# Router logits computed with the token rows stationary and the gate columns moving

### Which function is being tuned?

```python
xn = layernorm(x)
x = x + attention(xn) + ffn(xn)         # attention: conv1d, 16 heads, blocks of 128 tokens

# ffn, T = 2048, H = 512, F = 800, E = 8, K = 2
logits = xt @ gate_w.T                  # [T, 8]
probs = softmax(logits)
top_vals, top_idx = top_k(probs, 2)
top_vals = top_vals / sum(top_vals)
# y = sum over the two chosen experts of top_val * w2(silu(w1 xt) * (w3 xt))
```

### What does the change do?

The transposed rows `rT` become the stationary operand and the gate's 8 columns move, so each tile's logits land straight in the bank `logits` with tokens on partitions. The copies to `lT`, the turns, their semaphores and two banks go. `logits_done` now counts tiles (16) instead of batches (4).

```diff
--- before.py
+++ after.py
@@ -724,7 +724,6 @@
     xb = sb("xb", [P, NT, DM])
 
     rT = nc.alloc_sbuf_tensor_at("rT", [P, 3, DC, P], F32, offset=t["shared_at"])
-    lT = nc.alloc_sbuf_tensor_at("lT", [NE, 2, LEN], F32, offset=t["shared_at"] + 4 * 3 * DM)
     gTf = sb("gTf", [P, DC, NE])
     stats, mv = sb("stats", [P, NT, 6]), sb("mv", [P, NT, 2])
     var, std, rstd, tmp = (sb(n, [P, NT]) for n in ("var", "std", "rstd", "tmp"))
@@ -744,13 +743,12 @@
     zrow = nc.alloc_sbuf_tensor_at("zrow", [P, DM], F32, offset=A.pjb_at)
     base = nc.alloc_sbuf_tensor_at("base", [P, TPB, DM], F32, offset=A.cw_at)
 
-    logits, rank, total, LT_BANKS = banks[5], banks[6], banks[7], banks[1:3]
+    logits, rank, total = banks[5], banks[6], banks[7]
 
     x_loaded = [sem(f"x_loaded{b}") for b in range(BATCH)]
     gate_loaded, consts, dve_chain = sem("gate_loaded"), sem("consts"), sem("dve_chain")
     var_ready, std_ready, xn_ready, xn_stored = sem("var_ready"), sem("std_ready"), sem("xn_ready"), sem("xn_stored")
     front_xT, copied = sem("front_xT"), sem("copied")
-    lT_done, lT_copied = sem("lT_done"), sem("lT_copied")
     logits_done, shifted, exp_done = sem("logits_done"), sem("shifted"), sem("exp_done")
     picked_ready, rank_done, routed = sem("picked_ready"), sem("rank_done"), sem("routed")
     sent, padded = sem("sent"), sem("padded")
@@ -850,16 +848,7 @@
                 pe.wait_ge(gate_loaded, 16)
             pe.wait_ge(copied, i + 1)
             for c in range(DC):
-                last = mm(LT_BANKS[i // TPB % 2][0:NE, i % TPB * P:(i % TPB + 1) * P], gTf[:, c, :],
-                          rT[:, i % 3, c, :], start=c == 0, stop=c == DC - 1)
-            last.then_inc(lT_done, 1)
-
-        def transpose_logits(b):
-            pe.wait_ge(lT_copied, b + 1)
-            for n in range(TPB):
-                i = b * TPB + n
-                last = nc.tensor.transpose(logits[:, i * NE:(i + 1) * NE], lT[:, b % 2, n * P:(n + 1) * P],
-                                           ident[0:NE, 0:NE])
+                last = mm(logits[:, i * NE:(i + 1) * NE], rT[:, i % 3, c, :], gTf[:, c, :], start=c == 0, stop=c == DC - 1)
             last.then_inc(logits_done, 1)
 
         for i in range(NT + 2):
@@ -867,8 +856,6 @@
                 transpose_rows(i)
             if i >= 2:
                 router(i - 2)
-                if (i - 2) % TPB == 0 and i - 2:
-                    transpose_logits((i - 2) // TPB - 1)
             if i == BETWEEN[0]:
                 pe.wait_ge(A.zeroed, 4)
                 pe.wait_ge(A.x_lo, TPB)
@@ -879,7 +866,6 @@
                     if j % DC == 0:
                         pe.wait_ge(A.conv_pieces_lo, j // DC + 1)
                 A.pe_conv(CONV_BANKS[0], 0, js)
-        transpose_logits(BATCH - 1)
         A.pe_conv(CONV_BANKS[1], 1, range(TAPS * DC))
         pe.wait_ge(shifted, 1)
         A.pe_conv(CONV_BANKS[2], 2, range(TAPS * DC // 2))
@@ -912,13 +898,9 @@
             else:
                 a.wait_ge(front_xT, i - TPB + 1)
             if i >= 3:
-                a.wait_ge(lT_done, i - 2)
+                a.wait_ge(logits_done, i - 2)
             s.activation(rT[:, i % 3, :, :], banks[RING[i % 3]][:].rearrange("p (c t) -> p c t", c=DC), ACT.Copy)\
                 .then_inc(copied, 1)
-
-        def copy_lT(b):
-            a.wait_ge(lT_done, (b + 1) * TPB)
-            s.activation(lT[:, b % 2, :], LT_BANKS[b % 2][0:NE, :], ACT.Copy).then_inc(lT_copied, 1)
 
         deviations(0)
         for i in range(NT):
@@ -927,9 +909,6 @@
             hi(i)
             if 2 <= i < 2 + WSPLITS:
                 A.hi_piece(nc.scalar, i - 2)
-            if i % TPB == 1 and i > 1:
-                copy_lT(i // TPB - 1)
-        copy_lT(BATCH - 1)
         a.wait_ge(A.small_loaded, 16 * A.small)
         for n in range(PROJ):
             if n == 0:
@@ -1003,7 +982,7 @@
         d.wait_ge(A.small_loaded, 16 * A.small)
         v.tensor_scalar(A.bqs, A.bqs, SCALE, None, ALU.mult).then_inc(A.bias_scaled, 1)
 
-        d.wait_ge(logits_done, BATCH)
+        d.wait_ge(logits_done, NT)
         lg = logits[:, 0:NT * NE].rearrange("p (i e) -> p i e", e=NE)
         link(v.tensor_reduce(col[:, 0, :], lg, AX, ALU.max, negate=True))
         v.tensor_tensor(work[:], lg, over_experts(col[:, 0, :]), ALU.add).then_inc(shifted, 1)
```

### Where does the old version spend its time?

The page is one execution under the profiler, slowest core; times in us unless marked ns, Lnnn a source line. Parts: engine busy times, 40 slices in busy tenths (PEclk is TensorE's granted clock), DMA queues, the critical chain, the costliest instruction groups (busy, mean ns, idle before and its releaser), DMA issues. The chain is left out here.

```text
span 941.3 us, 17920 instructions
## 1 busy us (share of the span) xinstructions
PE 875.5 (93%) x5163; PEld 760.8 (81%) x5164; DVE 695.8 (74%) x1359; ACT 319.1 (34%) x867; POOL 496.9 (53%) x350
## 2 busy tenths in 40 slices
PE   4799899899999999999999999999979999999775
PEld 2478677799999999999999999999867777777564
DVE  6934984788778787788877887778849838863981
ACT  4325663421222222222222212222235615643671
POOL 2603771692923905839058391900027766775775
PEclk9899999999999999999999999999999999999998
DMA  9312547554632533625426364412051043115111
GB/s 337 110 45 91 203 189 267 166 177 111 173 113 72 161 111 86 190 68 174 111 76 183 76 183 106 136 37 45 23 168 45 24 139 130 46 45 168 34 46 67
DMA packets 118581, 111.42 MB, mean 118 GB/s; under 512 B 86608, under 2 KB 91728, under 8 KB 118544
## 3 DMA queue, kind: packets, MB, share of 16 engines
q1 hardware_dynamic: 26352, 65.05, 20.9%
q10 hardware_dynamic: 84912, 22.03, 10.3%
q0 software_dynamic: 7280, 23.86, 7.5%
HBM read 81.03 MB, written 29.88 MB: 118 GB/s over the span
## 5 line engine op out<-in xcount | busy, mean ns | idle before, releaser
L1424 DVE STREAM_TRANSPOSE banks<-act 32x224 f32<-32x224 f32 x624 | 263.9, 423 | 11.4
L89 PE MATMUL bank<-whi,xTh 128*128 x624 | 215.6, 345 | 3.4 <-POOL wlo L1173 2.1
L91 PE MATMUL bank<-whi,xTl 128*128 x624 | 215.4, 345 | 0.0
L90 PE MATMUL bank<-wlo,xTh 128*128 x624 | 214.8, 344 | 0.0
L1173 POOL TENSOR_TENSOR wlo<-shared,whi 128x1536 fp32r<-128x1536 f32 (+1 forms) x42 | 151.3, 3603 | 3.4
L1166 POOL CAST whi<-shared 128x1536 fp32r<-128x1536 f32 (+2 forms) x49 | 67.5, 1377 | 156.9 <-PE bank L1326 154.9
L89 PEld LDWEIGHTS bank<-whi,xTh 128*128 128x128 f32 x624 | 117.2, 188 | 6.7 <-issue 4.5
L90 PEld LDWEIGHTS bank<-wlo,xTh 128*128 128x128 f32 x624 | 117.4, 188 | 2.4
L91 PEld LDWEIGHTS bank<-whi,xTl 128*128 128x128 f32 x624 | 117.1, 188 | 0.7
L1359 ACT ACTIVATE aTh<-banks 128x896 fp32r<-128x896 f32 x39 | 35.9, 920 | 172.2 <-DVE banks L1424 172.2
L89 PE MATMUL bank<-whi,aTh 128*128 x234 | 91.2, 390 | 1.9 <-DVE aTh L1433 1.9
(11 more groups left out here) (278 smaller groups left out, 1624.7 us busy)
## 6 DMA issues: line engine op xcount, KB each, us to landing
shared<-in_experts SPq DMA_DIRECT2D x28, 768.0 KB, 4.4
shared<-in_experts SPq DMA_DIRECT2D x14, 832.0 KB, 4.7
expert_rows<-ysb ACTq DMA_DIRECT2D x39, 256.0 KB, 2.1
xrow<-dispatched_rows ACTq DMA_DIRECT2D x148, 64.0 KB, 2.8
xb<-in_x SPq DMA_DIRECT2D x4, 1024.0 KB, 8.3
first_raw<-in_experts SPq DMA_DIRECT2D x4, 768.0 KB, 9.5
res<-in_x SPq DMA_DIRECT2D x12, 256.0 KB, 5.2
out<-res SPq DMA_DIRECT2D x12, 256.0 KB, 2.5
```

Of the source, the lines that this page charges most:

```text
L89: nc.tensor.matmul(out, hi, rhi, start=first, stop=False)
L90: nc.tensor.matmul(out, hi, rlo, start=False, stop=False)
L91: return nc.tensor.matmul(out, lo, rhi, start=False, stop=last)
L1424: last = v.transpose(aT[32 * j:32 * (j + 1), :, 32 * i:32 * (i + 1)], act[32 * i:32 * (i + 1), :].rearrange("p (c f) -> p c f", c=AC) [:, ...
```

### How fast was the old version?

| | before |
|---|---|
| time, median of 3 | 943.46 us |
| profiled execution, own time | 942.87 us |
| its span | 941.3 us |
| TensorE matmul busy | 875.5 us (93%) |
| VectorE busy | 695.8 us (74%) |
| ScalarE busy | 319.1 us (34%) |
| GpSimd busy | 496.9 us (53%) |
| TensorE busy, 30 to 50 us, granted clock | 17.99 us, 0.93 |
| TensorE busy, 50 to 61 us, granted clock | 11.00 us, 1.00 |
| router products (L853), 128 instructions | 18.3 us |
| turns of logits (L861), 16 instructions | 1.8 us |
| copies of logits (L921), 4 instructions | 2.3 us |

### Faster or slower?

Change in run time: +1.2%.

The change made the kernel slower: 954.41 us (median of 7 runs, 947.86 to 957.65) against 943.05 us for the kernel before (median of 7 runs, 940.45 to 943.56). The medians lie 1.2% apart; over all the runs the ratio is put at 1.0115, with a 95% interval of 1.0089 to 1.0141.

What follows compares the result with a forecast made beforehand. The prediction took TensorE's own work from 46 us to the rank product as the bound; 0.75 us for dropped turns plus 0.3 us for six router tiles, about 1.1 us, gave 942.3 us, range 940.2 to 944.0.

Steps and rivals of the forecast that it cites:

- the rival case of 946.1 us: Router tiles: loads not hidden, 0.192 us per instruction; six tiles lose 3.4 us against 0.75 saved; slower given 0.10.
- TensorE sets the pace from 46 us to the rank product: From 46 us to the rank product at 74.56 us, TensorE's own work counts; scatter, experts and attention move by its saving.
- The logits come 2.5 us sooner: At the routing: logits some 2.5 us sooner, but VectorE only waits that lead away before TensorE's rank product.
- Two turns of logits behind 46 us: TensorE behind 46 us: two dropped groups of turned logits, with a small gap, save about 0.75 us.
- The tile's term: Router tiles on TensorE: 0.05 us saved per tile, 0.3 us for the six tiles behind 46 us.
- A tile's eight instructions cost 0.12 us each: Router tile before: 0.97 us, 0.12 us per instruction by 128 moving columns; afterwards full loads set 0.11 us each.
- If the loads ran at half that pitch: Router tiles: eight-column products let loads run at half the 0.11 us spacing; 2 us more goes, to about 940.3 us.

### Why was the prediction wrong?

The forecast was 942.3 us, about 1.1 us faster; measured were 954.41 us, 11.4 us slower than the 943.05 us of the kernel before, outside the range of 940.2 to 944.0 us and past the rival case of 946.1 us. The main cause is TensorE's clock. With the gate's 8 columns as the moving side, TensorE stayed at 1.2 GHz from 20.6 us until 75.2 us in the profiled execution, though it was busy the whole time from 37 us on; before the change it was at 2.4 GHz from 32.6 us on. With nothing altered but the width of the moving side (the gate's columns 16 times over, 128 in all, same loads, still no turns and copies) the clock rose at 34.1 us and the kernel took 939.46 us, 0.34% less than before the change (interval 0.14 to 0.53%).

Point by point:

- *TensorE sets the pace from 46 us to the rank product, and what it gains or loses there moves the scatter, the first expert and the end alike.* Right, and that is why the loss is whole: the scatter came 13.52 us later, the last expert product 14.46 us and the end 14.8 us later. With wide columns the scatter came 2.49 us earlier, the last expert product 2.75 us and the end 3.8 us; the last 1 us arose behind the experts, and its cause is open.
- *The logits come 2.5 us sooner, and that lead is waited away.* They came 10.70 us later. With the moving side widened they came 3.67 us sooner (57.61 us against 61.28) and the rank read 2.49 us sooner (72.07 against 74.56), so part of the lead was waited away as said.
- *Two turns of logits behind 46 us are worth 0.75 us, the tiles 0.05 us each, 0.3 us together.* The tile's term was too small, already by its own figures: 0.97 us less eight times 0.11 is 0.09. At full clock a tile takes 0.81 us instead of 0.97, 0.16 us less, about 1 us for six tiles. From the transposes of tile 12 (46 us in both) to the second convolution the work shrank from 15.16 us to 12.74 us in the widened kernel: 2.4 us where 1.1 were forecast. Much of it lies at the seams, where TensorE's load side sat idle before the change and doesn't with the rows stationary. One tile's loads and the next convolution load, first before the change, then in the widened kernel:

```profile
49.59 0.75 PEld L853 LDWEIGHTS bank<-rT,gTf 128*8 128x8 f32 x8 [0.17 <-issue]
50.56 0.19 PEld L89 LDWEIGHTS banks<-f_xTh,f_cw 128*128 128x128 f32 x1 [0.22 <-issue]
```

```profile
49.17 0.97 PEld L852 LDWEIGHTS bank<-gTf,rT 128*128 128x128 f32 x8
50.06 0.19 PEld L89 LDWEIGHTS banks<-f_xTh,f_cw 128*128 128x128 f32 x1
```

- *A tile's eight instructions cost 0.12 us each by their 128 moving columns; then the load takes over, at 0.11 us.* The 0.11 was right at full clock, the 0.12 was misread. Inside a tile the products already followed each other at 0.11 us before the change: eight of them span 1.04 us, one lasts 0.27, and the difference over seven is 0.11. With 128 moving columns and full loads it is 0.11 as well (1.06, 0.275). The tile's other 0.2 us stood behind its last product. The Trainium skill, "TensorE: Matmul & The Clock Gate", section "LDWEIGHTS (loading the stationary operand)", puts a load's time at its columns divided by 1.2, an estimate of 107 ns for 128 columns. The trace agrees in the spacing at full clock (0.11 us). It doesn't at half clock (1.56 us a tile, 0.20 us an instruction), nor in the recorded length of a single load, 0.19 us at full and 0.33 us at half clock; the measurements decide.
- *If the loads ran at half that pitch, 2 us more would go.* They didn't: 0.11 us stayed. By its own figures that case was worth 2.6 us (48 instructions, 0.054 us each).
- *The strongest way to the slower side: the loads don't hide, 0.192 us an instruction, 1.5 us a tile, 946.1 us.* A tile did take 1.56 us, but not for that reason: with the same loads and a high clock it takes 0.81. That the two numbers are alike does not bear the reason out. The half clock also slows every transpose and every convolution product beside it (0.43 us instead of 0.23).

The step that failed is the one that isn't in the sum: the new products and loads, and all the work beside them, were priced at the clock of the kernel before, and a change of the granted clock was put at nothing without a reason. The runs showed in its place 1.56 us a tile instead of 0.81, and 954.41 us with 8 moving columns against 939.46 us with 128. The trace before had the hint. At 28 us, behind 5.1 us of waiting, the clock stood at 0.50 and rose at 32.6 us, and what ran meanwhile were transposes, one router tile and one group of turned logits (3.52 us busy in 28 to 32 us). The change takes the moving columns of the router products among them from 128 to 8. The Trainium skill, in the same page's section "🔬 Part 1: The HAM clock gate (the "warmup" mystery)", says that TensorE is throttled by default and that activity releases the throttle. By that rule the half clock behind the wait is expected, and the trace agrees (0.50 at 28 us). But being busy was not enough here: the changed kernel kept the half clock at 13.00 busy of 13.00 us (37 to 50 us), and with each narrow product made twice TensorE was busy in every microsecond from 20 to 50 us and still at 0.50 to 0.52.

Where the rise matters was shown too: with 128 columns in the first eight tiles alone the kernel took 941.33 us (ratio to before 0.9970, interval 0.9948 to 0.9992), and the eight narrow tiles behind them, each followed by a convolution step of 512 columns, ran at a clock of 1.00 from 41 us on.

How much is lost depends on when the clock comes back. In another run of the unaltered changed kernel it came back at 56.95 us instead of 75.18 us, and the kernel took 947.82 us instead of 957.65. What decides between these two moments stays open. The early rise stood just behind two convolution steps in a row (six products of 512 columns, 53.58 to 56.29 us), but in the slower run the same two steps (53.02 to 55.73 us) brought none; there the clock rose only in the second convolution. Why narrow products leave the clock down isn't shown either, only that they do in this kernel and that widening them ends it.

### What carries over to other kernels?

Before making TensorE's moving side narrower, look in the trace before for a stretch where the granted clock goes from 0.50 to 1.00, and at what runs in it: a change to those products kept this whole stage at half pace. Where the load of the stationary side sets the pace anyway, moving more columns than are needed can be free: at full clock a tile took 0.81 us with 8 and with 128, and with 128 the clock rose. A busy engine in the profile isn't a fast engine: read the granted clock and the distance between equal products beside the busy time.

### What did the runs show of the hardware?

- TensorE can be busy without a gap for 38 us (37 to 75 us) at 1.2 GHz, and can fall from 2.4 to 1.2 GHz while busy: with each narrow tile made twice, the engine had no idle time from 14 us on, and the clock went from 1.00 to 0.50 at 20.4 us and again at 71.7 us.
- A granted clock of 1.00 in a view can mean that nothing was recorded. In the second run of the changed kernel it read 1.00 throughout 14 to 75 us, though the trace's clock entries begin at 56.95 us, while 512-column products stood 0.43 us apart up to 56 us and 0.23 us after. The distance between equal products is the surer witness. It also warns against the mean clocks of single runs: the changed kernel's run of 957.55 us has a mean of 0.988, that of 947.86 us 0.986. That the same gap is behind these two isn't shown.
- Plain float32 products with a 128x128 stationary load take 0.81 us for eight at full clock, whether 8 or 128 columns move. At half clock eight take 1.56 us with 8 columns and 1.71 us with 128 (29.29 to 31.00 us, with the first eight tiles widened).
